# Graph kernel: node products computed in the first phase beside the edge messages, one stacked message product, row scatters partly ahead of the second phase

## The edit

The node products, their square, variance and scaling, the loads of `xn` and the stores of `hd` move from phase a into the first phase, three batches ahead of the edges. The gathered rows of source and destination are put side by side on 128 columns, so a batch has four transposes in place of eight and one message product with 128 input rows in place of two with 65 and 64; ACT then copies the whole product with the bias into `run`, and DVE scans in place. The root and the reciprocal of a batch's variances are taken once for edges and nodes together: ACT takes the root (`deviation`) after `relu` of the same batch, and DVE takes the reciprocal (`roots`) at the head of the next batch, ahead of `norm`. The back-turned product `pM` has one buffer, not two. Eight batches of scatters (32 transfers) go between the last gather and the first addition of phase a, 12 between phases a and b, and the other 348 are spread over phase b (380 before, 12 of the 392 ahead of it). Scatters read a ring of their own (`hsc`).

```diff
--- before.py
+++ after.py
...
+FILL = 8
 KB = 112
...
 
+def scattered_by(b):
+    first = (FILL + RING - 1) * G
+    return first + (ET - first) * (b + 1) // NB
+
...
+            def load_xn(b, r):
+                sp.dma_start(xn[0:D, r, :], xt[:, ds(b * 2 * EB, 2 * EB)]).then_inc(n_xin[r], 16)
+
+            def store_hd(b, r):
+                hold(n_hd, done(b))
+                sp.dma_start(h_rows[:, ds(b * CH, CH), :], hdr[:, r, :].rearrange("p (c d) -> p c d", c=CH)).then_inc(n_hout[r], 16)
 
             def windows(b, r, k):
                 after(sp, p1_step, done(b - RING))
                 load_srow(b, r, p1_srow)
                 after(sp, p1_run, done(b - RING))
                 load_keep(b, r, pen_row, p1_keep)
+                if inside(b + RING):
+                    hold(n_mm, done(b))
+                    load_xn(b + RING, r)
                 if not (isinstance(b, int) and b < RING):
                     store_h(b - RING, r)
-            over(sp, NB, windows)
+                    store_hd(b - RING, r)
+            over(sp, NB, windows, tail=1)
 
             a, bb = phase["a"], phase["b"]
-
...
+            def load_scatter(b, r):
+                sp.dma_start(hsc[:, r, :], hrow[:, ds(b * (G * D), G * D)]).then_inc(b_hin[r], 16)
+
+            for b in range(NB - RING, NB):
+                store_hd(b, b % RING)
+            for b in range(RING):
+                load_scatter(b, b)
             sp.wait_ge(p1_step, NB)
             for b in range(RING):
                 load_srow(b, b, a["srow"])
-            sp.wait_ge(cols_made, 1)
-            for b in range(RING):
-                load_xn(b, b)
             sp.wait_ge(p1_run, NB)
             for b in range(RING):
                 load_keep(b, b, nf_row, a["keep"])
             for b in range(NB - RING, NB):
                 store_h(b, b % RING)
+                n = b - NB + RING
+                sp.wait_ge(b_hs[n], 64)
+                load_scatter(RING + n, n)
             for r in range(RING):
                 sp.wait_ge(p1_hout[r], 16 * turns(r))
             for b in range(RING):
...
+            for b in range(RING, NB + RING + 3):
+                r = b % RING
+                if b < NB:
+                    sp.wait_ge(bb["up"], done(b - RING))
+                    load_axe(b, r)
+                    sp.wait_ge(bb["run"], done(b - RING))
+                    load_keep(b, r, nf_row, bb["keep"])
+                    sp.wait_ge(bb["same"], done(b - RING))
+                    load_srow(b, r, bb["srow"])
+                while scattered < NB and scattered_by(b - RING - 2) >= (scattered - RING + 1) * G:
+                    sp.wait_ge(b_hs[scattered % RING], 64 * (scattered // RING))
+                    load_scatter(scattered, scattered % RING)
+                    scattered += 1
...
-                    nc.gpsimd.indirect_dma_start(rows[:, r, g, :], None, x,
+                    half_row = (g // G) * D
+                    nc.gpsimd.indirect_dma_start(rows[:, r, g % G, half_row:half_row + D], None, x,
                                                  at(gidx[:, b * 2 * G + g:b * 2 * G + g + 1])).then_inc(p1_gath[r], 16)
                 if b == 1:
                     masks()
@@ -403,6 +428,19 @@
                 col = b * G + g
                 nc.gpsimd.indirect_dma_start(table_, at(addi[ph][:, col:col + 1]), sums[:, b % 2, g, :], None,
                                              compute_op=ALU.add).then_inc(into, 16)
+
+            def scatter_h(b, g):
+                r, col = b % RING, b * G + g
+                if g == 0:
+                    pool.wait_ge(b_hin[r], 16 * (b // RING + 1))
+                nc.gpsimd.indirect_dma_start(hd, at(sput[:, col:col + 1]), hsc[:, r, g * D:(g + 1) * D], None,
+                                             bounds_check=NPAD - 1, oob_is_err=False).then_inc(b_hs[r], 16)
+
+            for r in range(RING):
+                pool.wait_ge(n_hout[r], 16 * turns(r))
+            for b in range(FILL):
+                for g in range(G):
+                    scatter_h(b, g)
 
             pool.wait_ge(tables_zeroed, 16 * (NB + RING * (NB // RING) + G + G + 1))
...
 
-            def scatter_h(b):
-                r = b % RING
-                pool.wait_ge(b_hin[r], 16 * (b // RING + 1))
-                for g in range(G):
-                    col = b * G + g
-                    nc.gpsimd.indirect_dma_start(hd, at(sput[:, col:col + 1]), hring[:, r, g * D:(g + 1) * D], None,
-                                                 bounds_check=NPAD - 1, oob_is_err=False).then_inc(b_hs[r], 16)
-
-            for r in range(RING):
-                pool.wait_ge(phase["a"]["hout"][r], 16 * turns(r))
-            for b in range(RING - 1):
-                scatter_h(b)
+            for n in range(FILL * G, scattered_by(-1)):
+                scatter_h(n // G, n % G)
             for b in range(NB):
-                if b + RING - 1 < NB:
-                    scatter_h(b + RING - 1)
+                for n in range(scattered_by(b - 1), scattered_by(b)):
+                    scatter_h(n // G, n % G)
                 pool.wait_ge(phase["b"]["addi"], done(b))
                 pool.wait_ge(phase["b"]["sums"], done(b))
                 after(pool, b_sc, 64 * b)
...
-            def node_part(b, r, k):
+                nc.scalar.activation(xT[:, q, :].rearrange("d (p g) -> d p g", g=G), pT.rearrange("d (g p) -> d p g", g=G),
+                                     ACT.Copy).then_inc(p1_xTs, 1)
+
+            def message(b, r, k):
                 q = r % 2
                 act.wait_ge(p1_b, done(b))
                 after(act, p1_mm, done(b - 2))
-                nc.scalar.activation(run[D:P, q, :], half(pB, q)[D:P, :], ACT.Copy).then_inc(p1_uT, 1)
+                nc.scalar.activation(run[:, q, :], half(pB, q), ACT.Identity, bias=bias[:, 0:1]).then_inc(p1_msg, 1)
+
+            def square(m, r):
+                q = r % 2
+                act.wait_ge(n_mm, done(m))
+                after(act, p1_var, lap(m - 4))
+                nc.scalar.activation(sqn[:, q, :], half(pD, q), ACT.Square).then_inc(n_sq, 1)
+
+            def deviation(b, q):
+                act.wait_ge(p1_var, lap(b))
+                nc.scalar.activation(dev[:, q, :], var[:, q, :], ACT.Sqrt, scale=1.0 / D, bias=eps[:, 0:1]).then_inc(p1_sd, 1)
 
...
-                q = r % 2
                 act.wait_ge(p1_cent, done(b))
...
-                                     bias=eps[:, 0:1]).then_inc(p1_sd, 1)
+                nc.scalar.activation(sq[:, r % 2, :], cent[:, r % 2, :], ACT.Square).then_inc(p1_sq, 1)
 
             def first_pass(b, r, k):
                 old = last_of(b, r, k)
+                if inside(b + 2):
+                    square(b + 2, (r + 2) % RING)
                 if not (isinstance(b, int) and b == 0):
                     copy(*old)
                 if inside(b + 1):
@@ -499,13 +535,18 @@
                 zeros(b, r, k)
                 if not (isinstance(b, int) and b == 0):
                     spreads(*old)
-                node_part(b, r, k)
+                message(b, r, k)
                 relu(b, r, k)
+                deviation(b, r % 2)
+            for m in range(2):
+                square(m, m)
+                deviation(m - 2, m)
             act.wait_ge(cols_made, 1)
             evac(0, 0, 0)
-            over(act, NB, first_pass)
+            over(act, NB, first_pass, tail=1)
             copy(NB - 1, (NB - 1) % RING, (NB - 1) // RING)
             spreads(NB - 1, (NB - 1) % RING, (NB - 1) // RING)
+            deviation(NB, NB % 2)
             for t in range(G):
                 clear(axe_rows[t], ds(NB // RING * 16, ET - NB // RING * 16), ET - NB // RING * 16)
                 act.dma_start(axe[t][L:LT, :], zero[:, 0:D]).then_inc(tables_zeroed, 16)
...
-                def square(b, r, k):
-                    q = r % 2
-                    act.wait_ge(a_mm, done(b))
-                    after(act, a_var, done(b - 2))
-                    nc.scalar.activation(sq[:, q, :], half(pQ, q), ACT.Square).then_inc(a_sq, 1)
-
-                def deviation(b, r, k):
-                    q = r % 2
-                    act.wait_ge(a_var, done(b))
-                    nc.scalar.activation(factor[:, q, 0, :], total[:, q, 1, :], ACT.Sqrt, scale=1.0 / D,
-                                         bias=eps[:, 0:1]).then_inc(a_sd, 1)
...
-                        square(b, r, k)
                     if not (isinstance(b, int) and b == 0):
                         sums_out(*last_of(b, r, k))
-                    if ph == "a":
-                        deviation(b, r, k)
                 over(act, NB, second_pass)
                 sums_out(NB - 1, (NB - 1) % RING, 0)
...
             ch = Chain(dve, setup_chain)
             v.memset(zero[:, :], 0.0).then_inc(zero_made, 1)
-            v.memset(xT[D:D + 1, :, :], 1.0)
-            v.memset(w2[:, D:2 * D], 0.0)
+            v.memset(xn[D:D + 1, :, :], 1.0)
+            v.memset(wmsg[0:D, D:2 * D], 0.0)
```

(194 more changed lines are left out.)

67 lines of the change are left out of this document (21 added, 46 removed).

## The computation

```python
# x [100000, 64]; src, dst, edge_weight [50000], edges sorted by dst
msg = relu(concat([x[dst], x[src] - x[dst]]) @ W_edge + b_edge)
agg = segment_max(msg, dst, 100000); agg = where(isfinite(agg), agg, 0)
h = layernorm(x + agg + x @ W_res + b_res)          # eps 1e-5
a1 = segment_sum(w[:, None] * h[src], dst, 100000)
a2 = clip(sigmoid(alpha)) * segment_sum(w[:, None] * a1[src], dst, 100000)
out = layernorm(h + clip(a2 - h, -10, 10))
```

## The kernel as it stood

| | |
|---|---|
| median of 3 runs | 3380.76 us (3377.92 to 3382.62) |
| profiled execution: own time, span | 3382.09 us, 3380.3 us |
| mean granted clock of TensorE (share of full) | 0.692 |
| busy: PE, DVE, ACT, POOL | 80%, 49%, 24%, 75% |
| first and last gather (starts) | 4.96 us, 1019.85 us |
| first addition of phase a (start) | 1066.48 us |
| 100 to 1100 us: busy PE, DVE, ACT, POOL; clock; DMA share | 764.27, 569.63, 377.75, 730.91 us; 0.68; 0.52 |
| 1200 to 1300 us (phase a): the same | 100.00, 54.50, 14.62, 79.76 us; 0.50; 0.74 |
| 2100 to 2900 us (phase b): the same | 588.87, 244.28, 24.14, 647.25 us; 0.74; 0.47 |
| one node reduction and one node scaling on DVE (L795, L805) | 0.69 us each |
| one square root of the variance on ACT (L490) | 0.30 us |

### Profiler output for the unedited kernel

How to read it: one execution, slowest core, us unless ns; L and a number is a source line. 1 busy time by engine, 2 the same in 40 slices (tenths; PEclk the granted TensorE clock), 3 DMA queues, 4 the chain that set the end, 5 groups by cost and what they waited for, 6 DMA issues and landing times.

```text
span 3380.3 us, 53082 instructions
## 1 busy us (share of the span) xinstructions
PE 2699.5 (80%) x12740; PEld 2119.3 (63%) x12740; DVE 1653.9 (49%) x6612; ACT 808.5 (24%) x2160; POOL 2534.7 (75%) x2070
## 2 busy tenths in 40 slices
PE   4888766778768999999997877777777777763998
PEld 2444444444446999999997766767667676662333
DVE  5555555555555555555554433323233232332998
ACT  2333433333342111111110000000000000001999
POOL 7777777777773777777778888888888888886443
PEclk8656777766775555555555877777776777775999
DMA  5555455555556777777776544444444444433997
GB/s 153 152 157 151 150 150 156 151 157 149 150 151 155 150 150 150 150 148 152 149 149 132 125 99 105 96 102 102 96 105 97 102 101 98 105 70 81 292 296 255
DMA packets 410401, 476.77 MB, mean 141 GB/s; under 512 B 164243, under 2 KB 258288, under 8 KB 410356
## 3 DMA queue, kind: packets, MB, share of 16 engines
q1 hardware_dynamic: 216484, 311.65, 31.8%
q0 software_dynamic: 150528, 61.61, 17.5%
q10 hardware_dynamic: 43344, 103.04, 8.0%
HBM read 298.30 MB, written 180.49 MB: 142 GB/s over the span
## 4 chain that ended last, share of the span: by engine, by line
POOL 45%; PE 28%; issue 20%; DMA 4%; DVE 3%; ACT 1%; POOLq 0%; ACTq 0%; SPq 0%; DVEq 0%
POOL early L397 23%; POOL ax L404 15%; PE pQ L981 10%; POOL hd L420 7%; PE pB L946 5%; PE pM L972 5%; DMA ax<-sums,addi_b 3%; PE pT L960 2%; DVE late L828 1%; PE pQ L1004 1%; PE pT L1006 1%; PE pT L1004 1%; PE pT L1007 1%; PE pQ L1006 1%; PE pQ L1007 1%
## 5 line engine op out<-in xcount | busy, mean ns | idle before, releaser
L397 POOL DMA_INDIRECT early<-in_x,gidx x784 | 773.0, 986 | 241.9 <-issue 238.5
L404 POOL DMA_INDIRECT axe<-sums,addi_a x392 | 614.6, 1568 | 201.3 <-issue 127.3
L404 POOL DMA_INDIRECT ax<-sums,addi_b x392 | 623.7, 1591 | 125.8 <-issue 118.6
L972 PE MATMUL pM<-vals,early 128*128 128x64 f32 x1960 | 339.7, 350 | 326.8 <-ACT sums L527 326.8
L972 PEld LDWEIGHTS pM<-vals,early 128*128 128x128 f32 x1960 | 325.6, 261 | 347.3 <-issue 347.3
L950 PE MATMUL pB<-ident,early 128*64 128x128 f32 x3136 | 498.9, 335 | 19.9 <-DMA early<-axe 19.9
L950 PEld LDWEIGHTS pB<-ident,early 128*64 128x64 f32 x3136 | 475.5, 177 | 30.2 <-issue 20.0
L420 POOL DMA_INDIRECT hd<-hring,sput x392 | 394.4, 1006 | 119.5 <-issue 112.5
L776 DVE SCALAR_TENSOR_TENSOR early<-srow,scolf,upto 128x128 f32<-128x128 int32 (+3 forms) x392 | 200.2, 548 | 529.0 <-PE pM L972 526.7
L527 ACT ACTIVATE sums<-pM 128x256 f32<-128x256 f32 x196 | 75.1, 383 | 1351.4 <-DMA ax<-sums,addi_b 1181.0
L759 DVE TENSOR_TENSOR_SCAN run<-keep,run,pB 64x512 f32<-64x512 f32 x194 | 246.0, 1268 | 259.0 <-PE pB L950 257.5
(11 more groups left out here) (119 smaller groups left out, 3629.3 us busy)
## 6 DMA issues: line engine op xcount, KB each, us to landing
srow<-in_src_row SPq DMA_DIRECT2D x294, 256.0 KB, 3.8
early<-axe SPq DMA_DIRECT2D x392, 128.0 KB
axe<-zero ACTq DMA_DIRECT2D x96, 512.0 KB
ax<-zero ACTq DMA_DIRECT2D x98, 256.0 KB
late<-in_xt SPq DMA_DIRECT2D x98, 256.0 KB, 3.8
keep<-nf_row SPq DMA_DIRECT2D x196, 128.0 KB, 3.2
hring<-hrow SPq DMA_DIRECT2D x196, 128.0 KB, 2.2
hd<-late SPq DMA_DIRECT2D x98, 256.0 KB, 2.1
```

The lines of the kernel that those rows point to most:

```text
L397: nc.gpsimd.indirect_dma_start(rows[:, r, g, :], None, x, at(gidx[:, b * 2 * G + g:b * 2 * G + g + 1])).then_inc(p1_gath[r], 16)
L404: nc.gpsimd.indirect_dma_start(table_, at(addi[ph][:, col:col + 1]), sums[:, b % 2, g, :], None, compute_op=ALU.add).then_inc(into, 16)
L972: ins = nc.tensor.matmul(half(pM, q)[:, i * D:(i + 1) * D], lhs, vals[:, q, j * D:(j + 1) * D], start=(j == i), stop=(j == js[-1]))
```

## Expected

The prediction took GpSimd's queue to set the pace, or nearly, in all three indirect phases. Its sum was 3381 - 36 (phase a) - 42 (phase b) + 10 (later start) + 30 (loop) + 10 (catch-up) = 3353 us, range 3295 to 3420.

## Timing with the edit

The edit saved 1.2% of the run time.

The changed kernel takes 3341.0 us (median of 4 runs, 3329.8 to 3345.5) against 3381.7 us (4 runs, 3377.9 to 3384.7): ratio 0.9875, 95% interval 0.9849 to 0.9902, so 1.2% or 41 us faster. The profiled execution took 3345.5 us with a span of 3343.8 us; the mean granted clock of TensorE rose from 0.692 to 0.713.

A forecast was written before the change was run, and what follows sets the result against it.

The forecast's parts named there:

- the step on the first phase: First phase: a new loop slightly over GpSimd's pace loses 30 us, and batches unable to catch up cost about 10 us.
- Phase a, forecast 36 us shorter: Phase a: GpSimd's waits for TensorE, through indices VectorE makes, shrink when the node products leave; 36 us go.
- Phase b, forecast 42 us shorter: Phase b: 32 scatters leave it, at 1.31 us each, 42 us.
- A start of phase a that is 10 us later: Before phase a: loads queued behind the early scatters may start it some 10 us later.
- the idle 45.6 us: Between last gather and first addition: idle time of 45.6 us, into which the 32 moved scatters fit.
- a loop of 10.6 us: First phase: loop from counting to counting, estimated at 10.6 us, 0.3 over GpSimd's pace; 98 x 0.3 = 30 us lost.
- batches that can't catch up: First phase: batches no longer catch up with the late start as before, about 10 us more.
- 2.52 us from the start of counting to relu: First phase: first interval of the new loop, taken as 2.52 us in a stretch at the full clock.
- the mixed clock of the kernel before: First phase: clock of 0.68 assumed, putting the loop at 10.6 us, between 9.9 at full and 11.6 at half clock.

## Looking back

### Why the time came out near the prediction, and which steps were wrong

Forecast were 3353 us, and the changed kernel takes 3341 us against 3382 us before. The total is near, in part by luck: the step on the first phase was wrong, and what was lost there, 29.5 us where 40 were forecast, was lost by a cause that the forecast did not have.

- Phase a, forecast 36 us shorter because GpSimd waited for TensorE at the half clock: right, in size and in cause. It took 732.6 us in place of 770.3 us, and GpSimd's waits for the indices fell from 63.5 to 6.1 us. The kernel before with only half of its node products left out took 3337.1 us, with phase a at 730.2 us, though all node passes on DVE and all transfers stayed.
- Phase b, forecast 42 us shorter by 32 scatters of 1.31 us: right in kind, 30.7 us in size. The mis-sized term is what stands beside the scatters. With 3.55 of them for each batch some batches have three, and GpSimd waits for the sums in every ninth batch, behind three scatters only (ten waits, and one in the first batch): 14.4 us in 11 waits, against 4.8 us in 2 before. The additions also rose from 1591 to 1604 ns each, 392 x 13 ns = 5 us; why is open. 42 - 9.6 - 5 leaves 27 us, near the 30.7.
- A start of phase a that is 10 us later, as the loads of the early scatters stand in front of its loads, though the 32 scatters themselves fit into the idle 45.6 us: right in size (9.0 us), wrong in cause for the greater part. With the early scatters taken out, the gap between the last gather and the first addition was 38.5 us, with them 47.5 us. The loads made the first sums 3.6 us later; the other 5.4 us are the scatters, which did not fit: with a wait of 3.6 us for the first load they kept GpSimd until 47.2 us after the last gather, and the first addition followed at the usual step of 0.30 us. The idle time was 38.5 us and not 45.6 because the node products of two batches, 3.68 us each, had stood in front of the first sums and left with the change; with half of them taken out of the kernel before it was 42.7 us. So the gap as a whole grew by only 1.9 us.
- The first phase, forecast 40 us longer (30 for a loop of 10.6 us through counting, relu, root, reciprocal, `norm` and counting, 10 for batches that can't catch up): wrong, and neither term shows in the runs. The stretch of the gathers became 29.5 us longer, but not by this loop. In the trace after the change the loop takes 8.6 us with the counting at the full clock, GpSimd had no wait for TensorE in 784 gathers, and TensorE waited 297.6 us for gathers. With all node work in the first phase and the scan alone put back to PSUM, the gathers took 1008.5 us, 7.4 us less than before the change. The forecast added 2.52 us from the start of counting to relu, which in the kernel before held time in which ACT was busy with other work; after the change it is 1.87 us (608.56 to 610.43). It also added in full instructions of DVE that overlap: from the reciprocal to `norm` it is 2.1 us (603.37 to 605.47), where 2.5 were forecast. And it took the mixed clock of the kernel before, 0.68 from 100 to 1000 us, where it was 0.75 after the change: TensorE's busy time there fell from 686.3 to 618.7 us.

The cause in its place is the input of the running maximum. The change has ACT copy the message product to SBUF, and the scan then reads two SBUF inputs where it read one from PSUM. A scan of 1.28 us holds up a gather that GpSimd begins while it runs: 54 gathers took over 1.3 us, none before, and all 45 such gathers between 100 and 1000 us end 0.76 to 0.77 us after the end of a scan. What the 90 gathers that began beside a scan took over the ordinary 0.955 us adds up to 37 us. With the scan reading PSUM, all 95 that began beside one took 0.95 to 0.96 us. With the scan alone put back to PSUM the changed kernel took 3305.1 us; with the scan alone moved to SBUF the kernel before took 3413.9 us, against 3377.3 us for the kernel before beside it. Each way it is 36 to 37 us, so the added transfers (198 against 153 GB/s) are not the cause. By the Trainium skill, page "SBUF — State Buffer", section "Who interferes with whom", a DVE instruction with two SBUF inputs contends with a GpSimd instruction that reads SBUF, and one with at most one SBUF input outside the two-port modes does not. By that rule the traces agree, with 1.94 us for the gather beside the one scan and 0.95 us beside the other.

The main cause of the measured 41 us: node products taken out of a phase in which TensorE at the half clock was never idle (100.00 us busy from 1200 to 1300 us), worth 38 us, and scatters moved from phase b to the gap behind the gathers, worth 31 us in phase b; against them stand 37 us that the scan's SBUF input costs the gathers. Three smaller terms complete it: the early scatters cost 9 us in the gap, the node products that left the gap give 7 us back, and the gathers without the scan's hold are 7 us faster than before. In all 38 + 31 - 37 - 9 + 7 + 7 = 37 us, and the spans of the two traces differ by 36.5 us. The medians differ by 41 us, as the profiled run of the changed kernel was its slowest of four (3345.5 us, median 3341.0 us). The node work itself costs its new phase nothing.

### What to carry to other kernels

Where GpSimd's queue of indirect transfers sets the pace, an instruction of DVE is also priced by where its inputs lie: a scan of 1.28 us with two SBUF inputs cost a gather up to 1 us, though no engine shows a wait; it appears only as a dearer mean, and as a few transfers of double length. Look at the mean of the pacing instruction in its old and new neighbourhood first, and at its longest ones beside the other engines' timeline. And build a new loop's length from intervals between dependent instructions only after asking what filled each interval: in a kernel with slack, such intervals hold the slack as well. The same holds for idle time that is to be filled: take off it what the change itself removes in front of its end, here 7 of 45.6 us.

### What the runs showed of the hardware

- A gather that began 0.1 us or more into a scan with two SBUF inputs ended 0.76 to 0.77 us after that scan in the changed kernel (63 gathers); one that began ahead of the scan, or in its first 0.09 us, took the ordinary 0.95 to 0.96 us (26 gathers). In the kernel before with its scan in SBUF 39 of the 56 gathers over 1.3 us between 100 and 1000 us ended 0.82 to 0.83 us after the scan, the others 0.94 to 0.98 us (1.97 us for one that began 0.14 us into the scan). The scan itself was hardly slowed: 1.27 to 1.28 us in SBUF, with seven of 1.29 to 1.34 us in the changed kernel, and 1.26 to 1.27 us from PSUM.
- Short instructions of DVE do the same. In the kernel before, 30 gathers began 0.05 to 0.30 us into an instruction of 0.42 us with two SBUF inputs (L687, first pair of rows); they took 0.96 to 1.20 us and ended 0.82 to 0.83 us after it. 28 began 0.05 to 0.20 us into one of the same length and shape with one input in PSUM (L691, second pair), and took 0.95 to 0.96 us. The number of input tiles is not all: 17 gathers that began 0.1 to 0.2 us into the comparison `early<-srow,key` (TENSOR_SCALAR with one input tile, 0.43 to 0.47 us) took 1.15 to 1.19 us.

```profile
650.18 0.43 DVE L687 SCALAR_TENSOR_TENSOR late<-late 128x256 f32<-128x256 f32 x1 [1.85 <-ACT late L483]
650.28 1.15 POOL L397 DMA_INDIRECT early<-in_x,gidx  x1 [0.30 <-issue]
```

```profile
177.68 0.42 DVE L691 SCALAR_TENSOR_TENSOR late<-late,pM 128x256 f32<-128x256 f32 x1
177.75 0.95 POOL L397 DMA_INDIRECT early<-in_x,gidx  x1 [0.30 <-issue]
```

- Such short holds are likely why the gathers with the scan from PSUM (mean 976 ns) are faster than before the change (986 ns): between 40 and 1000 us 42 gathers were over 1.1 us there, 79 in the kernel before. No run moved the short instructions alone, so this is not shown.
- Runs of the changed kernel spread over 15.7 us (4 runs), those with the scan from PSUM over 5.4 us (4 runs). That the spread comes from which gathers meet a scan is likely, and not shown.
